# A state space scan whose steps take one state, four chunks and half of the tokens

## The chip, the cores and the metric

The kernel runs on one core of one Trainium2 chip. The metric is the time on the device in microseconds, from the first to the last instruction of the program and the little around them; runs of the same kernel are compared by their median. A core has four computing engines, each with a queue of its own that it works off in order: TensorE (PE in the profile, its weight loads PEld), VectorE (DVE), ScalarE (ACT) and GpSimd (POOL). They meet through semaphores alone. SBUF is the large memory on the chip; PSUM has eight banks of 512 fp32 columns on 128 partitions, and TensorE writes its results there. GpSimd works on SBUF only.

## What is computed

The program is a decoder of four layers, each with three sublayers, on 1024 tokens (4 sequences of 256) with 256 features. The change is in one of the twelve sublayers, the selective state space model of layer 2. After a projection to 512 features, a convolution and a softplus, it computes for each feature e and each of 16 states n, along the tokens l of a sequence:

```
A = -jnp.exp(A_log)
def step(h, inp):
    d_l, B_l, C_l, x_l = inp
    A_bar = jnp.exp(d_l[:, :, None] * A)
    h = h * A_bar + (d_l * x_l)[:, :, None] * B_l[:, None, :]
    y_l = jnp.einsum('ben,bn->be', h, C_l)
    return (h, y_l)
y_apply_D = y + x * W_D
y_skip = y_apply_D * _silu(skip)
return resid + y_skip @ W_out
```

The result goes through a residual sum and a layer norm, as each sublayer's does.

## The kernel before

The whole program is one function, `decoder`, which runs the twelve sublayers one after another. A sublayer is a row of blocks; in a block each engine has a list of instructions written out by hand, in this order and no other, and at a block's end the engines meet at a barrier. `l2_attn` is the sublayer of the change, and `l2_scan` its block.

Features lie on the partitions, in four chunks of 128; the 1024 tokens lie along the free dimension. `delta`, `x`, `gate` and `dx` (delta times x) are kept for all four chunks. `bc3` holds B and C of all 16 states, split so that a bf16 product gives them back at full precision. TensorE multiplies it with a column of `pick_bf`, which spreads one state's row of B or C over all 128 partitions, in PSUM.

A step of the scan is one state n and one pair of chunks: 2 pairs times 16 states are 32 steps. A step does this, for both chunks e of its pair, over all 1024 tokens:

- TensorE spreads the state's B over banks 0 and 1 (L1591) and its C over banks 2 and 3 (L1600).
- ScalarE copies B into SBUF, into one of two halves of `b_copy`, which lies in the memory of `xpad` (L1636), and makes the decays, exp(delta times -exp(A_log)), into `decay` (L1645). The first token of each sequence keeps a decay of 0, which is what restarts the recurrence.
- The drive is dx times B, into one of the four buffers of `drive`. VectorE makes that of the pair's first chunk, reading B in PSUM (L1660); GpSimd makes that of the second, reading `b_copy` (L1627). GpSimd waits for both scans of the step before, so that its product and a scan never run side by side.
- VectorE runs the recurrence with one scan instruction for each chunk (L1674), state from decay and drive, all three in SBUF. Then it multiplies each state with C in PSUM, the "weighing", into the buffer that held the drive (L1679).
- TensorE adds the weighed states up over the 16 states by multiplying them with the identity into banks 4 to 7 (L1581).

After the 16 states of a pair VectorE adds x times D to the sums (L1687) and multiplies with the gate (L1689). ScalarE's order in a step is decay, decay, copy of the next step's B. VectorE's is scan, scan, weighing, weighing, drive of the next step.

Of the kernel before, what the change touches and what calls it, by code (L numbers as in the profile page):

```python
# [15 lines left out]
ACT = mybir.ActivationFunctionType  # L16
# [5 lines left out]
P = 128  # L22
B, S, D = 4, 256, 256
T = B * S
# [1424 lines left out]
def l2_attn(k, w):  # L1449
# [7 lines left out]
    with ExitStack() as ctx:  # L1457
# [13 lines left out]
        decay, drive = k.sb(ctx, "l2_decay", [P, 2, T]), k.sb(ctx, "l2_drive", [P, 4, T])  # L1471
        state = k.sb(ctx, "l2_state", [P, 2, T])
# [71 lines left out]
        with nc.Block("l2_softplus") as block:  # L1544
# [9 lines left out]
            def _(dve):  # L1554
                for c in range(chunks):
# [8 lines left out]
        names = ("b_spread", "c_spread", "b_copied", "b_used", "driven", "decay_ready", "decay_used",  # L1564
                 "weighed", "summed")
        b_spread, c_spread, b_copied, b_used, driven, decay_ready, decay_used, weighed, summed = (
            k.sem("l2_" + n) for n in names)

        b_copy = xpad[:, :, :, :].rearrange("p c b t -> p (c b t)")[:, :2 * T].rearrange("p (n t) -> p n t", n=2)
        steps = [(pair, n) for pair in range(2) for n in range(states)]  # L1570
        by_batch = lambda t: t.rearrange("p (b t) -> p b t", b=B)
        yT = flat(area[0])
        with nc.Block("l2_scan") as block:
            @block.tensor
            def _(pe):
                def sums(i, e):

                    pe.wait_ge(weighed, 2 * i + e + 1)
                    _, n = steps[i]
                    for half in range(HALVES):  # L1580
                        last = nc.tensor.matmul(k.bank(4 + 2 * e + half), k.identity[:, :],  # L1581
                                                drive[:, (2 * i + e) % 4, half * HALF:(half + 1) * HALF],
                                                start=n == 0, stop=n == states - 1, skip_group_check=True)
                    last.then_inc(summed, 1)

                def spread_b(i):
                    n = steps[i][1]
                    if i:
                        pe.wait_ge(b_used, i)
                    for half in range(HALVES):  # L1590
                        last = nc.tensor.matmul(k.bank(half), pick_bf[:, n:n + 1].broadcast_to([96, P]),  # L1591
                                                bc3[:, half * HALF:(half + 1) * HALF], start=True, stop=True)
                    last.then_inc(b_spread, 1)

                def spread_c(i):
                    n = steps[i][1]
                    if i:
                        pe.wait_ge(weighed, 2 * i)
                    for half in range(HALVES):
                        last = nc.tensor.matmul(k.bank(2 + half), pick_bf[:, states + n:states + n + 1]  # L1600
                                                .broadcast_to([96, P]),
                                                bc3[:, half * HALF:(half + 1) * HALF], start=True, stop=True)
                    last.then_inc(c_spread, 1)

                spread_b(0)
                spread_c(0)
                for i in range(len(steps)):
                    if i + 1 < len(steps):
                        spread_b(i + 1)
                    if i == states:  # L1610
                        pe.wait_ge(k.sem("l2_gated"), 2)
                    sums(i, 0)
                    if i + 1 < len(steps):
                        spread_c(i + 1)
                    sums(i, 1)

            @block.gpsimd
            def _(pool):
                for i, (pair, n) in enumerate(steps):
# [855 lines left out]
```

## Time and profile before

| | us |
|---|---|
| median of 3 runs | 2290.28 (2287.39 to 2292.98) |
| the profiled execution | 2290.69 |
| its span, first to last instruction | 2288.9 |
| VectorE busy in the span | 1271.6 |
| GpSimd busy in the span | 253.6 |
| block `l2_scan`, first matmul to the next block's first | 670.1 to 943.5 |

A profile gives for each engine the time in which it worked, for each group of equal instructions their count and mean duration, and for each idle stretch what ended it. An engine that is idle costs nothing unless another one waits for it. So one looks first for the engine that is hardly idle in the stretch in question, then for what the others wait for.

### The profile page before, as it was taken

What the parts mean: (1) busy time and instruction counts of PE and PEld (TensorE: products, weight loads), DVE (VectorE), ACT (ScalarE), POOL (GpSimd) and SP (SyncE); (2) the same over time, 40 slices, a digit from 0 to 9 for tenths busy, and PEclk for the clock granted to TensorE, in tenths of its full rate; (3) what the DMA queues carried; (4) which work ended last, traced back from release to release, by engine and by line L of the source; (5) the groups of instructions that cost most, each with busy time, mean ns of one, the idle gap of its engine ahead of it and who ended that gap; (6) DMA issues with size and microseconds to landing.
All of it is one profiled execution on the core that took longest, in us unless ns stands there. A gap on an engine that the chain in (4) does not pass through costs nothing. (4 is left out here: it accounts for less than half of the span.)

```text
span 2288.9 us, 25404 instructions
## 1 busy us (share of the span) xinstructions
PE 1893.1 (83%) x8989; PEld 1106.2 (48%) x8990; DVE 1271.6 (56%) x2123; ACT 806.8 (35%) x1349; POOL 253.6 (11%) x256
## 2 busy tenths in 40 slices
PE   6899599844646666748999979989977999999998
PEld 4566246532312222435555553355645565555555
DVE  3457522467459999679999954434643222222224
ACT  2257211135354333127888832215621111111111
POOL 0100202021003322320000011110050000000000
PEclk9999799977778889875555579997997999999999
DMA  1100000110000000100000000000001323223220
GB/s 73 60 1 2 19 0 22 48 42 1 26 0 1 0 0 0 56 11 1 1 1 1 2 28 0 0 0 1 2 11 55 111 82 95 87 89 89 87 80 19
DMA packets 25002, 68.93 MB, mean 30 GB/s; under 512 B 3456, under 2 KB 10880, under 8 KB 23488
## 3 DMA queue, kind: packets, MB, share of 16 engines
q1 hardware_dynamic: 24896, 67.55, 9.3%
q8 instruction: 62, 1.02, 0.2%
q14 instruction: 44, 0.36, 0.1%
HBM read 66.23 MB, written 1.31 MB: 30 GB/s over the span
## 5 line engine op out<-in xcount | busy, mean ns | idle before, releaser
L2317 PE MATMUL psum<-XT,l3f_wgu 128*128 128x512 f32 x768 | 337.4, 592 | 0.0
L2359 DVE TENSOR_TENSOR l3f_h<-l3f_silu,psum 128x512 f32<-128x512 f32 x96 | 66.0, 688 | 363.1 <-ACT l3f_silu L2343 363.1
L2317 PEld LDWEIGHTS psum<-XT,l3f_wgu 128*128 128x128 f32 x768 | 145.9, 190 | 163.8 <-issue 161.3
L1581 PE MATMUL psum<-l_drive,consts 128*128 128x512 f32 x256 | 148.5, 710 | 92.3 <-DVE l_drive L1679 92.3
L2343 ACT ACTIVATE l3f_silu<-psum 128x512 f32<-128x512 f32 x96 | 57.3, 597 | 430.6 <-PE psum L2317 430.6
L2308 PE MATMUL psum<-l3f_wd,l3f_h 128*128 128x256 f32 x784 | 177.0, 379 | 0.0
L1903 ACT ACTIVATE l2x_rings<-psum,l2x_mx,l2x_q_s 128x1024 f32<-128x1024 f32 x128 | 154.2, 1205 | 47.1 <-DVE l2x_mx L1861 45.8
L2308 PEld LDWEIGHTS psum<-l3f_wd,l3f_h 128*128 128x128 f32 x784 | 149.0, 190 | 40.7 <-issue 23.0
L424 POOL TENSOR_TENSOR rstd<-var,minus_half 128x1 f32<-128x1 f32 x104 | 66.2, 637 | 914.0 <-DVE var L395 914.0
L1859 DVE TENSOR_REDUCE l2x_mx<-psum 128x1 f32<-128x1024 f32 x128 | 156.0, 1218 | 9.8 <-PE psum L1826 8.1
L1836 PEld LDWEIGHTS psum<-l2x_id,l2x_rings 128*128 128x128 f16 x1024 | 98.8, 141 | 126.0 <-DVE l2x_rings L1869 126.0
L1674 DVE TENSOR_TENSOR_SCAN l_state<-l_decay,l_drive 128x1024 f32<-128x1024 f32 x64 | 144.7, 2303 | 4.2 <-ACT l_decay L1645 1.2
L1836 PE MATMUL psum<-l2x_id,l2x_rings 128*128 128x128 f16 x1024 | 132.5, 311 | 16.3 <-DVE l2x_rings L1869 14.7
L1826 PE MATMUL psum<-l2x_kT,l2x_qT 48*128 48x512 bf16 x256 | 130.2, 612 | 3.9 <-ACT l2x_rings L1903 2.9
L343 ACT ACTIVATE XT<-psum 128x256 f32<-128x256 f32 x96 | 36.9, 384 | 263.6 <-PE psum L364 263.6
L1581 PEld LDWEIGHTS psum<-l_drive,consts 128*128 128x128 f32 x256 | 54.6, 224 | 155.3 <-DVE l_drive L1679 100.2
L924 DVE TENSOR_REDUCE mx<-psum 128x2 f32<-128x512 f32 (+1 forms) x128 | 79.0, 619 | 64.4 <-PE psum L856 63.8
L1627 POOL TENSOR_TENSOR l_drive<-l_area,l_xpad 128x1024 f32<-128x1024 f32 x32 | 75.8, 2369 | 271.3 <-ACT l_xpad L1636 173.0
L1912 ACT ACTIVATE l2x_rings<-psum 128x1024 bf16<-128x1024 f16 x96 | 97.6, 1018 | 0.0
L1869 DVE TENSOR_SCALAR l2x_rings<-l2x_rings 128x1024 f16<-128x1024 f32 x128 | 87.4, 683 | 0.9 <-ACT l2x_rings L1903 0.9
L1636 ACT ACTIVATE l_xpad<-psum 128x1024 f32<-128x1024 f32 x32 | 32.7, 1023 | 152.3 <-PE psum L1591 152.3
L364 PE MATMUL psum<-consts,X 128*128 128x128 f32 x192 | 44.8, 318 | 49.5 <-DVE X L399 49.5
(439 smaller groups left out, 3099.9 us busy)
## 6 DMA issues: line engine op xcount, KB each, us to landing
l3f_wgu<-in_expert_gu SPq DMA_DIRECT2D x48, 256.0 KB, 2.6
l3f_c_all<-token_weights SPq DMA_DIRECT2D x32, 384.0 KB, 4.2
l3f_c_all<-token_weights SPq DMA_DIRECT2D x32, 256.0 KB, 4.3
l3f_wd<-in_expert_down SPq DMA_DIRECT2D x48, 128.0 KB, 2.4
l3f_c_all<-token_weights SPq DMA_DIRECT2D x32, 128.0 KB, 4.2
arena<-in_pack SPq DMA_DIRECT2D x1, 3660.0 KB, 11.9
arena<-in_pack SPq DMA_DIRECT2D x1, 3277.0 KB, 10.4
arena<-in_pack SPq DMA_DIRECT2D x1, 2688.0 KB, 9.9
```

The lines of the kernel that those rows point to most:

```text
L924: nc.vector.tensor_reduce(mx[:, p % 4, :], two_heads(p), AX.X, ALU.max, negate=True)\
L1581: last = nc.tensor.matmul(k.bank(4 + 2 * e + half), k.identity[:, :], drive[:, (2 * i + e) % 4, half * HALF:(half + 1) * HALF], start=n == ...
L1627: nc.gpsimd.tensor_tensor(drive[:, (2 * i + 1) % 4, :], dx[:, 2 * pair + 1, :], b_copy[:, i % 2, :], ALU.mult).then_inc(driven, 1)
L1674: nc.vector.tensor_tensor_scan(state[:, e, :], decay[:, e, :], drive[:, (2 * i + e) % 4, :], 0.0, ALU.mult, ALU.add).then_inc(decay_used, 1)
L1826: last = nc.tensor.matmul(k.bank(2 * (i % 2) + half), qT[rows, h // 2, tile * P:(tile + 1) * P], kT[rows, h // 2, half * HALF:(half + 1) * ...
L1836: last = nc.tensor.transpose(k.bank(4 + u % 2).bitcast(F16)[:, c * P:(c + 1) * P], e16[:, u % 3, c * P:(c + 1) * P], f16_id[:, :])
L1859: k.link(dve, "dve_step", nc.vector.tensor_reduce(mx[:, i % 4, 0:1], k.psum[:, 2 * (i % 2):2 * (i % 2) + 2, :], AX.XY, ALU.max, negate=True))
L1869: nc.vector.tensor_scalar(e16[:, u % 3, :], e[:, u % 3, :], 255.0, 1024.0, ALU.mult, ALU.add).then_inc(rounded, 1)
L1903: nc.scalar.activation(e[:, i % 3, :], k.psum[:, 2 * (i % 2):2 * (i % 2) + 2, :].rearrange("p b t -> p (b t)"), ACT.Exp, bias=mx[:, i % 4, ...
L1912: nc.scalar.activation(pT[:, u % 3, :, :], k.bank(4 + u % 2).bitcast(F16) .rearrange("p (c t) -> p c t", c=TILES), ACT.Copy, bias=-1024.0) ...
L2308: last = nc.tensor.matmul(k.bank(4 + t // 2)[:, t % 2 * D:(t % 2 + 1) * D], h[:, slot % 2, t * P:(t + 1) * P], wd[:, slot, :], start=False ...
L2317: last = nc.tensor.matmul(k.bank(2 * half + n), wgu[:, slot, c, n * P:(n + 1) * P], k.XT[:, c, half * HALF:(half + 1) * HALF], start=c == ...
```

## The change

A step is now one state, all four chunks and half of the tokens (two sequences, 512 columns): 2 halves times 16 states, again 32 steps.

- Decays are written to PSUM, to banks 2 and 3 in turn; the tile `decay` in SBUF is gone. The scan reads its decay there. B has bank 0, C bank 1, and the four sums have banks 4 to 7.
- All four drives are made by GpSimd from `b_copy`, in eight buffers of 512 columns. GpSimd is one step ahead with them: it makes the drives of step i+1 and then weighs chunk 3 of step i.
- For that weighing C is copied into SBUF too, to `c_copy`, of which there is one. VectorE weighs chunks 0 to 2, still with C in PSUM, and waits for ScalarE's copy as well, since the two engines read the same bank.
- VectorE's order in a step is scan 0, scan 1, weighing 0, scan 2, weighing 1, scan 3, weighing 2. The D term is added at half time, in step 16, and at the end; the eight gate products all stand at the end.

On GpSimd's queue, in the block of the scan: `l2_area3` is dx, `l2_xpad` is the copy of B (at L1635 that of C). Before:

```order
L1617 UNCONDITIONAL_BRANCH [waits barrier_Pool_Activation_PE_DVE_SP_gather]
L1627 TENSOR_TENSOR l2_drive<-l2_area3,l2_xpad 128x1024 [waits l2_b_copied]
L1627 TENSOR_TENSOR l2_drive<-l2_area3,l2_xpad 128x1024 [waits l2_decay_used,l2_b_copied]
L1627 TENSOR_TENSOR l2_drive<-l2_area3,l2_xpad 128x1024 [waits l2_summed,l2_decay_used,l2_b_copied] x30
L1573 UNCONDITIONAL_BRANCH
```

The same place after the change:

```order
L1618 UNCONDITIONAL_BRANCH [waits barrier_Pool_Activation_PE_DVE_SP_gather]
L1626 TENSOR_TENSOR l2_drive<-l2_area3,l2_xpad 128x512 [waits l2_b_copied]
L1626 TENSOR_TENSOR l2_drive<-l2_area3,l2_xpad 128x512 x3
L1626 TENSOR_TENSOR l2_drive<-l2_area3,l2_xpad 128x512 [waits l2_b_copied]
L1626 TENSOR_TENSOR l2_drive<-l2_area3,l2_xpad 128x512 x3
L1635 TENSOR_TENSOR l2_drive<-l2_state,l2_xpad 128x512 [waits l2_scanned,l2_c_copied]
L1626 TENSOR_TENSOR l2_drive<-l2_area3,l2_xpad 128x512 [waits l2_summed,l2_b_copied]
L1626 TENSOR_TENSOR l2_drive<-l2_area3,l2_xpad 128x512 [waits l2_summed] x3
```

One product a step has become five: two rounds of four drives, the weighing of step 0, then four drives and a weighing in turn to the end.

On ScalarE's queue, from the block's start (`l2_area0` is delta, `l2_xpad<-psum` a copy of B or C). Before, L1636 is the copy of B and L1645 the decays:

```order
L1636 ACTIVATE l2_xpad<-psum 128x1024 [waits l2_b_spread]
L1645 ACT_TABLE_LOAD
L1645 ACTIVATE l2_decay<-l2_area0,l2_a_neg 128x4x255 x2
L1636 ACTIVATE l2_xpad<-psum 128x1024 [waits l2_b_spread]
L1645 ACTIVATE l2_decay<-l2_area0,l2_a_neg 128x4x255 [waits l2_decay_used] x2
L1636 ACTIVATE l2_xpad<-psum 128x1024 [waits l2_driven,l2_b_spread]
```

After the change L1644 is the copy of B, L1650 that of C, and L1657 the decays:

```order
L1644 ACTIVATE l2_xpad<-psum 128x512 [waits l2_b_spread] x2
L1657 ACT_TABLE_LOAD
L1657 ACTIVATE psum<-l2_area0,l2_a_neg 128x2x255 [waits l2_starts_cleared]
L1657 ACTIVATE psum<-l2_area0,l2_a_neg 128x2x255
L1650 ACTIVATE l2_xpad<-psum 128x512 [waits l2_c_spread]
L1657 ACTIVATE psum<-l2_area0,l2_a_neg 128x2x255 [waits l2_scanned] x4
L1650 ACTIVATE l2_xpad<-psum 128x512 [waits l2_weighed_by_pool,l2_c_spread]
L1657 ACTIVATE psum<-l2_area0,l2_a_neg 128x2x255 [waits l2_scanned] x2
L1644 ACTIVATE l2_xpad<-psum 128x512 [waits l2_driven,l2_b_spread]
L1657 ACTIVATE psum<-l2_area0,l2_a_neg 128x2x255 [waits l2_scanned] x2
```

The copy of the next step's B stands at the end of a step as before, now behind a copy of C that waits for GpSimd's weighing.

The diff, cut to the scan (the semaphores' names and the tiles' declarations are left out):

```diff
             @block.gpsimd
             def _(pool):
-                for i, (pair, n) in enumerate(steps):
+                def drives(i):
                     pool.wait_ge(b_copied, i + 1)
-                    if i:
-                        pool.wait_ge(decay_used, 2 * i)
-                    if i >= 2:
-                        pool.wait_ge(summed, 2 * i - 2)
-                    nc.gpsimd.tensor_tensor(drive[:, (2 * i + 1) % 4, :], dx[:, 2 * pair + 1, :],
-                                            b_copy[:, i % 2, :], ALU.mult).then_inc(driven, 1)
+                    half = steps[i][0]
+                    for c in range(chunks):
+                        if i >= 2:
+                            pool.wait_ge(summed, 4 * i - 7 + c)
+                        nc.gpsimd.tensor_tensor(drive[:, (4 * i + c) % 8, :], dx[:, c, half * HALF:(half + 1) * HALF],
+                                                b_copy[:, i % 2, :], ALU.mult).then_inc(driven, 1)
+
+                drives(0)
+                for i in range(len(steps)):
+                    if i < last_step:
+                        drives(i + 1)
+                    pool.wait_ge(c_copied, i + 1)
+                    pool.wait_ge(scanned, 4 * i + 4)
+                    nc.gpsimd.tensor_tensor(drive[:, (4 * i + by_pool_chunk) % 8, :], state[:, by_pool_chunk, :], c_copy,
+                                            ALU.mult).then_inc(by_pool, 1)
             @block.scalar
             def _(act):
                 def copy_b(i):
                     act.wait_ge(b_spread, i + 1)
                     if i >= 2:
-                        act.wait_ge(driven, i - 1)
-                    nc.scalar.activation(b_copy[:, i % 2, :], k.psum[:, 0:2, :].rearrange("p b t -> p (b t)"),
-                                         ACT.Copy).then_inc(b_copied, 1)
+                        act.wait_ge(driven, 4 * i - 4)
+                    nc.scalar.activation(b_copy[:, i % 2, :], b_bank, ACT.Copy).then_inc(b_copied, 1)
+
+                def copy_c(i):
+                    act.wait_ge(c_spread, i + 1)
+                    if i:
+                        act.wait_ge(by_pool, i)
+                    nc.scalar.activation(c_copy, c_bank, ACT.Copy).then_inc(c_copied, 1)
+
+                def decays(i, c):
+                    half, n = steps[i]
+                    if 4 * i + c >= 2:
+                        act.wait_ge(scanned, 4 * i + c - 1)
+                    source = delta[:, c, half * HALF:(half + 1) * HALF].rearrange("p (b t) -> p b t", b=2)
+                    nc.scalar.activation(decay_bank(c).rearrange("p (b t) -> p b t", b=2)[:, :, 1:], source[:, :, 1:],
+                                         ACT.Exp, scale=a_neg[:, c, n:n + 1]).then_inc(decay_ready, 1)
 
                 copy_b(0)
-                for i, (pair, n) in enumerate(steps):
-                    for e in range(2):
-                        if 2 * i + e >= 2:
-                            act.wait_ge(decay_used, 2 * i + e - 1)
...
-                    if i + 1 < len(steps):
+                copy_b(1)
+                act.wait_ge(k.sem("l2_starts_cleared"), 1)
+                for i in range(len(steps)):
+                    decays(i, 0)
+                    decays(i, 1)
+                    copy_c(i)
+                    decays(i, 2)
+                    decays(i, 3)
+                    if 1 <= i < last_step:
                         copy_b(i + 1)
             @block.vector
             def _(dve):
...
+                def scan(i, c):
+                    dve.wait_ge(driven, 4 * i + c + 1)
+                    if i and c == by_pool_chunk:
+                        dve.wait_ge(by_pool, i)
+                    elif i:
+                        dve.wait_ge(by_dve, 3 * i - 2 + c)
+                    dve.wait_ge(decay_ready, 4 * i + c + 1)
+                    nc.vector.tensor_tensor_scan(state[:, c, :], decay_bank(c), drive[:, (4 * i + c) % 8, :], 0.0,
+                                                 ALU.mult, ALU.add).then_inc(scanned, 1)
+
+                def weigh(i, c):
+                    dve.wait_ge(c_copied, i + 1)
+                    dve.wait_ge(scanned, 4 * i + c + 1)
+                    nc.vector.tensor_tensor(drive[:, (4 * i + c) % 8, :], state[:, c, :], c_bank,
+                                            ALU.mult).then_inc(by_dve, 1)
...
+                for i in range(len(steps)):
+                    scan(i, 0)
+                    scan(i, 1)
+                    if i == states:
+                        gate_half(0)
+                    weigh(i, 0)
+                    scan(i, 2)
+                    weigh(i, 1)
+                    scan(i, 3)
+                    weigh(i, 2)
+                gate_half(1)
```

TensorE's order in a step is now: sums of chunks 0 and 1, spread of the next step's C (after VectorE's third weighing and after ScalarE's copy), sum of chunk 2, spread of B two steps ahead, sum of chunk 3 (after GpSimd's weighing).

## Rows read from the trace of the kernel before

**Rows 1.** The page's first part: busy us, share, instructions of each engine.

```profile
PE 1893.1 (83%) x8989; PEld 1106.2 (48%) x8990; DVE 1271.6 (56%) x2123; ACT 806.8 (35%) x1349; POOL 253.6 (11%) x256
```

**Rows 2.** By stretch: busy us and instructions by engine, TensorE's clock, DMA.

```profile
740.00:760.00 20.00, 11.74 (x28) 4.28 (x25) 19.82 (x13) 9.33 (x9) 5.61 (x3) 0.91 0.00 0
```

**Rows 3.** Groups of lines in the scan block: busy us, mean ns, idle before.

```profile
L1581 PE MATMUL psum<-l_drive,consts 128*128 128x512 f32 x256 | 148.5, 710 | 92.3 <-DVE l_drive L1679 92.3
L1674 DVE TENSOR_TENSOR_SCAN l_state<-l_decay,l_drive 128x1024 f32<-128x1024 f32 x64 | 144.7, 2303 | 4.2 <-ACT l_decay L1645 1.2 <-issue 0.4
L1627 POOL TENSOR_TENSOR l_drive<-l_area,l_xpad 128x1024 f32<-128x1024 f32 x32 | 75.8, 2369 | 271.3 <-ACT l_xpad L1636 173.0 <-DVE l_state L1674 98.3
L1679 DVE TENSOR_TENSOR l_drive<-l_state,psum 128x1024 f32<-128x1024 f32 x64 | 74.4, 1203 | 0.0
L1645 ACT ACTIVATE l_decay<-l_area,l_a_neg 128x1020 f32<-128x1020 f32 x64 | 71.5, 1139 | 9.9 <-DVE l_state L1674 8.1
...
L1636 ACT ACTIVATE l_xpad<-psum 128x1024 f32<-128x1024 f32 x32 | 32.7, 1023 | 152.3 <-PE psum L1591 152.3
```

**Rows 4.** Timeline of one step: start, duration in us, engine, line, operation.

```profile
746.58 4.47 DVE L1674 TENSOR_TENSOR_SCAN l_state<-l_decay,l_drive 128x1024 f32<-128x1024 f32 x2
...
750.58 1.03 ACT L1636 ACTIVATE l_xpad<-psum 128x1024 f32<-128x1024 f32 x1 [6.28 <-PE psum L1591]
750.97 2.32 DVE L1679 TENSOR_TENSOR l_drive<-l_state,psum 128x1024 f32<-128x1024 f32 x2
751.50 2.17 ACT L1645 ACTIVATE l_decay<-l_area,l_a_neg 128x1020 f32<-128x1020 f32 x2
751.68 2.37 POOL L1627 TENSOR_TENSOR l_drive<-l_area,l_xpad 128x1024 f32<-128x1024 f32 x1 [6.07 <-ACT l_xpad L1636]
...
753.21 1.21 DVE L1660 TENSOR_TENSOR l_drive<-l_area,psum 128x1024 f32<-128x1024 f32 x1
...
754.51 4.47 DVE L1674 TENSOR_TENSOR_SCAN l_state<-l_decay,l_drive 128x1024 f32<-128x1024 f32 x2
```

**Rows 5.** Line L1435 of GpSimd: duration ns, lowest, median and highest.

```profile
L1435 POOL TENSOR_TENSOR l3x_h<-l3x_h,l3x_own x16: 1262/1267/1275, 1689.8 to 1711.1; 128x512 f32<-128x512 f32 x16
```

**Rows 6.** Timeline around the same line.

```profile
1689.76 12.32 POOL L1435 TENSOR_TENSOR l3x_h<-l3x_h,l3x_own 128x512 f32<-128x512 f32 x10 [12.25 <-DVE l3x_h L1425]
...
1701.70 0.69 DVE L1425 TENSOR_TENSOR l3x_h<-psum,l3x_gated 128x512 f32<-128x512 f32 x1 [1.02 <-ACT l3x_gated L1416]
```

**Rows 7.** Groups of lines on ScalarE, shapes apart, whole span.

```profile
L2194 ACT ACTIVATE l2f_silu<-l2f_t_up 128x512 f32<-128x512 f32 x10 | 6.3, 630 | 22.1 <-DVE l2f_t_up L2123 22.1
...
L1510 ACT ACTIVATE l_area<-psum 128x512 f32<-128x512 f32 x8 | 4.8, 597 | 8.6 <-PE psum L229 8.6
...
L276 ACT ACTIVATE l0x_qT<-psum,l0x_bq,consts 128x512 f32<-128x512 f32 x4 | 2.9, 774 | 6.1 <-PE psum L229 6.1
```

**Rows 8.** Products of 512 columns on VectorE, by tile l3f_h: duration ns.

```profile
L2359 DVE TENSOR_TENSOR l3f_h<-l3f_silu,psum x96: 686/687/689, 1777.3 to 2265.7; 128x512 f32<-128x512 f32 x96
L2363 DVE TENSOR_TENSOR l3f_h<-l3f_h,l3f_c_all x96: 691/691/692, 1778.0 to 2266.5; 128x512 f32<-128x512 f32 x96
```

**Rows 9.** Timeline where VectorE waits for GpSimd.

```profile
240.68 0.64 POOL L414 TENSOR_TENSOR R<-R,arena 128x256 f32<-128x256 f32 x1
241.42 0.42 DVE L389 SCALAR_TENSOR_TENSOR R<-R,psum 128x256 f32<-128x256 f32 x1 [1.53 <-POOL R L414]
```

**Rows 10.** Timeline at the scan block's start and end.

```profile
670.08 1.01 PE L1591 MATMUL psum<-l_bc,l_pick 96*128 96x512 bf16 x2 [21.09 <-PEq L1544]
...
672.17 1.28 ACT L1645 ACT_TABLE_LOAD   x1
672.23 2.36 POOL L1627 TENSOR_TENSOR l_drive<-l_area,l_xpad 128x1024 f32<-128x1024 f32 x1 [91.25 <-ACT l_xpad L1636]
...
941.92 1.22 DVE L1689 TENSOR_TENSOR l_area<-l_area 128x1024 f32<-128x1024 f32 x1
...
943.46 8.62 PE L355 MATMUL psum<-arena,l_area 128*128 128x256 f32 x32 [2.89 <-PEq L1573]
```

More of the change, by code:

```diff
@@ L1470, in l2_attn @@
         a_neg = k.sb(ctx, "l2_a_neg", [P, chunks, states])
-        decay, drive = k.sb(ctx, "l2_decay", [P, 2, T]), k.sb(ctx, "l2_drive", [P, 4, T])
-        state = k.sb(ctx, "l2_state", [P, 2, T])
+        drive, state = k.sb(ctx, "l2_drive", [P, 8, HALF]), k.sb(ctx, "l2_state", [P, chunks, HALF])
         def finish(dve):
@@ L1575, in _ @@
             def _(pe):
[L1576 to L1584, printed above, removed]
@@ L1586, in spread_b @@
-                def spread_b(i):
-                    n = steps[i][1]
-                    if i:
[L1589 to L1603, printed above, removed]
+                def spread_b(i):
+                    if i:
+                        pe.wait_ge(b_copied, i)
+                    half, n = steps[i]
+                    nc.tensor.matmul(b_bank, pick_bf[:, n:n + 1].broadcast_to([96, P]),
+                                     bc3[:, half * HALF:(half + 1) * HALF], start=True, stop=True).then_inc(b_spread, 1)
@@ new lines, in spread_c, with sums @@
+                def spread_c(i):
+                    if i:
+                        pe.wait_ge(c_copied, i)
+                        pe.wait_ge(by_dve, 3 * i)
+                    half, n = steps[i]
+                    nc.tensor.matmul(c_bank, pick_bf[:, states + n:states + n + 1].broadcast_to([96, P]),
+                                     bc3[:, half * HALF:(half + 1) * HALF], start=True, stop=True).then_inc(c_spread, 1)
+                def sums(i, c):
+                    if c == by_pool_chunk:
+                        pe.wait_ge(by_pool, i + 1)
+                    else:
+                        pe.wait_ge(by_dve, 3 * i + c + 1)
+                    n = steps[i][1]
+                    if i == states:
+                        pe.wait_ge(gated, c + 1)
+                    nc.tensor.matmul(sum_bank(c), k.identity[:, :], drive[:, (4 * i + c) % 8, :], start=n == 0,
+                                     stop=n == states - 1, skip_group_check=True).then_inc(summed, 1)
@@ new lines, in _ @@
+                for i in range(len(steps)):
+                    scan(i, 0)
+                    scan(i, 1)
+                    if i == states:
+                        gate_half(0)
[5 more added lines that the diff above has]
+                gate_half(1)
+                dve.wait_ge(gated, HALVES * chunks)
+                for half in range(HALVES):
+                    cols = slice(half * HALF, (half + 1) * HALF)
+                    for c in range(chunks):
+                        nc.vector.tensor_tensor(yT[:, c, cols], yT[:, c, cols], gate[:, c, cols], ALU.mult)
```

80 lines of the change are left out of this document (28 added, 52 removed).

## The prediction, made before the kernel ran

> **What bounds the kernel now.** The span is 2288.9 us and VectorE is busy in 56% of it [rows 1], which says nothing of one stage, so I went to the stage that the diff touches. In the table by stretch, 20 us inside the scan show VectorE busy for 19.82, TensorE for 11.74, ScalarE for 9.33, GpSimd for 5.61 [rows 2]: VectorE sets the pace. The groups of lines say what it does: 64 scans of 1024 columns at 2303 ns and 64 state-times-C products at 1203, with 1.2 us of waiting for a decay in all [rows 3]. The timeline shows one step: two scans at 746.58, two weighings at 750.97, a drive of 1.21 at 753.21, the next scans at 754.51, so 7.93 us for two chunks of 1024 columns [rows 4]. Consecutive VectorE instructions overlap: two of 1.20 us fill 2.32, so one costs its duration less 0.08. GpSimd makes the other drive in 2369 ns and sits idle for 271 us around it [rows 3].
>
> **VectorE's work after the change.** There are again 32 steps, each of 4 chunks of 512 columns: the same columns, but the drives leave VectorE, and one weighing in four too. A product of 512 columns costs 687 ns [rows 8], so a scan of 512 is about (2303-171)/2+171 = 1.24 us, 171 being what is left of a product's 687 at no columns when 1024 cost 1203. Less overlap, four scans and three weighings are 4 x 1.16 + 3 x 0.61 = 6.47 us a step against 7.93. That the scan reads its decay from PSUM has no row; a product with a PSUM operand costs 687 and one with both in SBUF 691 [rows 8], so I take no difference. If VectorE still set the pace, 32 x 1.46 = 47 us would go. I hold that it no longer does.
>
> **The new ring.** Follow GpSimd and ScalarE through one step, by their orders in the section on the change. GpSimd: drives(i+1), four products, then its weighing of step i. ScalarE: decays(i,0), decays(i,1), copy_c(i), decays(i,2), decays(i,3), copy_b(i+1). There are two waits between them: copy_c(i) overwrites the only c_copy, so it waits for GpSimd's weighing of step i-1; drives(i+1) read the b_copy that copy_b(i+1) makes, and that stands at the end of ScalarE's step, behind copy_c(i). So: weighing i-1 on GpSimd, copy_c(i), two decays, copy_b(i+1), four drives, weighing i. Nothing in this ring overlaps anything else in it, and b_copy's second buffer doesn't help, because copy_b(i+1) can't be issued ahead of copy_c(i). In step 0 the ring is open (copy_b(0) and copy_b(1) both stand ahead of the loop); it closes with copy_c(1).
>
> Its length, term by term:
> copy_c and copy_b, 512 columns out of PSUM: 597 ns each [rows 7], 1.19 us.
> Two exponentials of 510 columns with a scale read from a tile. 1020 columns cost 1139 ns [rows 3]; copies of 1024 and 512 columns cost 1023 and 597 [rows 3, 7], so 510 columns less save 0.42: 0.71 us each, 1.42. The output is now PSUM, for which no row exists. Bounds: 597 ns, a copy out of PSUM, and 774, with two operands from tiles [rows 7]. A 512-column function from SBUF at 630 ns [rows 7] is nearest, plus the pointer that it lacks, so I keep 0.71.
> Overlap of ScalarE's four: the copy at 750.58 lasts 1.03 and the decay behind it starts at 751.50 [rows 4], 0.10 each time, so minus 0.30.
> ScalarE to GpSimd: the copy ends at 751.61, GpSimd starts at 751.68 [rows 4]: 0.07.
> Five GpSimd products of 512 columns: 1267 ns each [rows 5]; ten in a row fill 12.32 us, so 1.23 from one start to the next [rows 6]: 4 x 1.23 + 1.27 = 6.19.
> GpSimd to ScalarE has no row. GpSimd to VectorE: end at 241.32, start at 241.42 [rows 9]: 0.10.
> Sum: 1.19 + 1.42 - 0.30 + 0.07 + 6.19 + 0.10 = 8.67 us a lap, against 7.93 now.
>
> Does anything in the ring wait for something outside it? decays(i,2) and (i,3) wait for scans (i,0) and (i,1), whose drives were made before the weighing of i-1, and VectorE, with 6.47 us of work in 8.67, has them done some 2 us before copy_c(i) starts. GpSimd's weighing wants scan(i,3): copy_c(i) ends, then a weighing, a scan, a weighing, a scan, 3.6 us, so that is ready 4.3 us after copy_c(i) began, while GpSimd comes to it at about 7.3. TensorE spreads C as soon as VectorE's third weighing is over, about 4 us ahead of copy_c; it makes as many sums as before and half the spreads, and its clock is out of the ring. The sums of the step behind, which free the drive buffers, lie a step ahead of need. The gating of the first half now stands in VectorE's step 16, four operations of about 0.7 us, and falls into the 2.2 us that VectorE waits there anyway, with at most 1 us over, inside the 3 us of slack before GpSimd's weighing. I cost it at nothing; without that cover it would be 1 us, once.
>
> **The sum.** Start: the first spread is at 670.08 as now [rows 10]. GpSimd's first product starts now at 672.23 [rows 10], and the spread and the copy ahead of it are half as wide, so at 671.4. It then runs nine products, 8 x 1.23 + 1.27 = 11.1, to 682.5; the table load of 1.28 us [rows 10] hides there. copy_c(1) starts at 682.6. Thirty laps later copy_c(31) starts at 682.6 + 30 x 8.67 = 942.7. Tail: the copy 0.6, weighing, scan, weighing, scan 3.6, GpSimd's weighing 0.1 + 1.3, the last sum 0.9 (the mean is 0.71 [rows 3]; the rest is an allowance for the lower clock after an idle stretch), the last D term 0.7, then the eight gate products of 512 columns which stand behind all of it, 7 x 0.61 + 0.69 = 5.0: 954.9. Now the last one ends at 943.14 and the next matmul starts at 943.46 [rows 10], 0.32 later: 955.2 against 943.5, **11.7 us more**. (Now the tail has only the last pair of chunks to gate, two products of 1.22 us [rows 10]; the other two ran in the middle.) Outside the block the code is the same. The profiled execution took 2290.69 us, 1.8 over its span, and the median of the runs is 2290.28, so the two bases agree within 0.4: 2290.7 + 11.7 = **2302.4 us**.
>
> A rule that speaks against this change: a product of 512 columns costs 1267 ns on GpSimd [rows 5] and 687 on VectorE [rows 8], and each one on GpSimd is a piece of the ring. The Trainium skill says the same in GPSIMD Engine Reference, § 4.1 Engine selection: elementwise work on a tile belongs on VectorE, GpSimd being about twice as slow with two inputs. By that rule the fourth weighing would have stayed where it was: a lap of 7.44 with VectorE at 7.08, and the sum 2302.4 - 30 x 1.23 = 2266.
>
> **The rivals.**
> *The busy sums decide.* Suppose that I misread the order and GpSimd and ScalarE do run side by side. Then VectorE's 6.47 us a step decide, with GpSimd's 6.15 just under: 30 x (6.47 - 8.67) = -66 us, so 2236. For it: each engine alone has room. Against it: both waits stand in the code and a queue is in order. It decides from the point where copy_b(i+1) no longer waits for copy_c(i). Chance 0.08.
> *The ring is there, but cheaper.* It takes 0.39 us less a lap (8.28) to come out even. Two exponentials at 0.60 into PSUM give 8.45, 2296; with crossings at half their price as well 8.36, 2293, within 0.2% of no change. Chance of ending within 0.2%: 0.10. The Trainium skill (ScalarE: Activation LUTs, § Step-by-step: what each stage is for) has it that ScalarE writes PSUM faster than SBUF, without a figure. Reading PSUM rather than SBUF is worth 33 ns here [rows 7]; twice that a lap would make the sum 2300.
> *The ring, dearer.* Exponentials at 0.77, each crossing 0.05 more: 8.89, 2309; 1 or 2 us more if TensorE comes at the lower clock into the next stage after the longer stretch of VectorE work. Part of the forecast.
> *GpSimd is held up by the scans.* In the kernel before no GpSimd product runs beside a scan: each starts after both have ended, by its wait on them [rows 4]. After, scans run beside the drives throughout. Rows that exclude a cost exist only for a VectorE product with one operand in PSUM: at 1701.70 it runs beside GpSimd's and that takes its usual 1267 [rows 5, 6]. If half of the 4.6 us of scans a step held GpSimd up, the lap would be 11.0 and the time 2290.7 + 11.7 + 30 x 2.3 = 2371. The Trainium skill (SBUF — State Buffer, § Who interferes with whom) says that a VectorE instruction with two inputs in SBUF contends with GpSimd's reads and one with a single input there doesn't; by that rule the decay's move to PSUM takes just this cost away. Chance 0.08, most of it against.
>
> **How the numbers follow.** Forecast (a lap of 8.43 to 9.0): 0.74, 2302.4, its own range 2295 to 2313. Cheaper ring 0.10, busy sums 0.08, held up 0.08. A measurement of this kernel can tell 0.2%, 4.6 us, from no change: faster is a lap under 8.13, slower one over 8.43. Faster 0.09, same 0.10, slower 0.81. The range leaves out the two far rivals (0.16) and takes in the cheap ring and some dearness: 2290 to 2318.
>
> **What would show it.** In the profile after: copy_c of one step to that of the next 8.7 us; VectorE's first weighing of a step waits about 2 us for ScalarE, some 65 us in all; copy_c waits for GpSimd in 30 of 32; the first drive of each step waits about 2.3 us for copy_b; GpSimd busy about 160 x 1.27 = 203 us in the scan, VectorE down to some 215. I am wrong if GpSimd's products take over 1.3 us beside scans, if VectorE shows no idle time between its second scan and first weighing, or if the decays into PSUM are far from 0.71.

## The result, and the profile after

| | before | after |
|---|---|---|
| median of 5 runs | 2290.28 us | 2303.57 us |
| lowest and highest | 2287.39, 2293.05 | 2299.25, 2306.57 |
| span of the profiled execution | 2288.9 | 2301.8 |
| scan block, first spread of B to the next block's first matmul | 273.4 | 284.3 |
| all the rest of the span | 2015.5 | 2017.5 |

The ratio is 1.0056, with a 95% interval of 1.0039 to 1.0073: slower, and clear of noise. The forecast was 2302.4 us. Of the 12.9 us in the span, 10.9 lie in the scan block and 2.0 in the rest. Where a spread of runs below looks wide, some of them were disturbed on the chip; the experiments are therefore read by the spans of their undisturbed profiled executions and by the length of the scan block in them.

The page's first part answers to [rows 1]: VectorE has lost 47 us of work and GpSimd gained 121, and the program is longer.

```profile
PE 1905.4 (83%) x8925; PEld 1097.1 (48%) x8926; DVE 1224.9 (53%) x2196; ACT 822.9 (36%) x1445; POOL 374.4 (16%) x384
```

In the scan block the groups of lines answer to [rows 3] (busy us, mean ns, then idle time before them and its releasers):

```profile
L1626 POOL TENSOR_TENSOR l_drive<-l_area,l_xpad 128x512 f32<-128x512 f32 x128 | 158.0, 1266 | 164.5 <-ACT l_xpad L1644 164.5
L1685 DVE TENSOR_TENSOR_SCAN l_state<-psum,l_drive 128x512 f32<-128x512 f32 x128 | 152.6, 1213 | 4.5 <-ACT psum L1657 4.5
L1657 ACT ACTIVATE psum<-l_area,l_a_neg 128x510 f32<-128x510 f32 x128 | 85.5, 686 | 42.4 <-DVE l_state L1685 42.4
L1691 DVE TENSOR_TENSOR l_drive<-l_state,psum 128x512 f32<-128x512 f32 x96 | 64.2, 669 | 62.4 <-ACT l_xpad L1650 62.4
...
L1635 POOL TENSOR_TENSOR l_drive<-l_state,l_xpad 128x512 f32<-128x512 f32 x32 | 40.4, 1262 | 4.5 <-DVE l_state L1685 4.5
L1650 ACT ACTIVATE l_xpad<-psum 128x512 f32<-128x512 f32 x32 | 19.1, 596 | 110.1 <-POOL l_drive L1635 110.1
L1644 ACT ACTIVATE l_xpad<-psum 128x512 f32<-128x512 f32 x32 | 18.7, 584 | 8.3 <-PE psum L1581 8.3
```

Each idle time stands with its cause. VectorE waits 62.4 us for the copy of C (L1650), the copy of C 110.1 us for GpSimd's weighing (L1635), and GpSimd's drives 164.5 us for the copy of B (L1644; 90 of them lie ahead of the block). Three engines wait for each other, and none is busy all the time: that is what a ring looks like. The timeline of one step answers to [rows 4] (start, duration, engine, line):

```profile
752.36 0.58 ACT L1644 ACTIVATE l_xpad<-psum 128x512 f32<-128x512 f32 x1
753.03 4.94 POOL L1626 TENSOR_TENSOR l_drive<-l_area,l_xpad 128x512 f32<-128x512 f32 x4 [2.47 <-ACT l_xpad L1644]
...
757.92 1.26 POOL L1635 TENSOR_TENSOR l_drive<-l_state,l_xpad 128x512 f32<-128x512 f32 x1
...
759.28 0.60 ACT L1650 ACTIVATE l_xpad<-psum 128x512 f32<-128x512 f32 x1 [3.66 <-POOL l_drive L1635]
759.77 1.29 ACT L1657 ACTIVATE psum<-l_area,l_a_neg 128x510 f32<-128x510 f32 x2
759.91 0.69 DVE L1691 TENSOR_TENSOR l_drive<-l_state,psum 128x512 f32<-128x512 f32 x1 [2.19 <-ACT l_xpad L1650]
...
761.00 0.58 ACT L1644 ACTIVATE l_xpad<-psum 128x512 f32<-128x512 f32 x1
761.66 4.94 POOL L1626 TENSOR_TENSOR l_drive<-l_area,l_xpad 128x512 f32<-128x512 f32 x4 [2.47 <-ACT l_xpad L1644]
...
767.91 0.60 ACT L1650 ACTIVATE l_xpad<-psum 128x512 f32<-128x512 f32 x1 [3.66 <-POOL l_drive L1635]
```

Read it from 759.28 on: copy of C, two decays, copy of B at 761.00, four drives from 761.66, GpSimd's weighing at 766.55 (left out), the next copy of C at 767.91. The lap is 8.63 us.

### The profile page after: what moved, and what is told of

Its sections match the earlier page's. It is cut to its first block and busy times, and to the rows that moved or that the text cites. A ratio compares the mean times of both kernels' runs of the same rounds, so it can differ in the third digit from the quotient of the medians.

```text
span 2301.8 us, 25766 instructions
## 1 busy us (share of the span) xinstructions
PE 1905.4 (83%) x8925; PEld 1097.1 (48%) x8926; DVE 1224.9 (53%) x2196; ACT 822.9 (36%) x1445; POOL 374.4 (16%) x384
## 5 line engine op out<-in xcount | busy, mean ns | idle before, releaser
L1601 PE MATMUL psum<-l_drive,consts 128*128 128x512 f32 x256 | 172.4, 786 | 80.0 <-POOL l_drive L1635 60.7
L1626 POOL TENSOR_TENSOR l_drive<-l_area,l_xpad 128x512 f32<-128x512 f32 x128 | 158.0, 1266 | 164.5 <-ACT l_xpad L1644 164.5
L1685 DVE TENSOR_TENSOR_SCAN l_state<-psum,l_drive 128x512 f32<-128x512 f32 x128 | 152.6, 1213 | 4.5 <-ACT psum L1657 4.5
L1657 ACT ACTIVATE psum<-l_area,l_a_neg 128x510 f32<-128x510 f32 x128 | 85.5, 686 | 42.4 <-DVE l_state L1685 42.4
L1691 DVE TENSOR_TENSOR l_drive<-l_state,psum 128x512 f32<-128x512 f32 x96 | 64.2, 669 | 62.4 <-ACT l_xpad L1650 62.4
L414 POOL TENSOR_TENSOR R<-X,arena 128x256 f32<-128x256 f32 x24 | 16.5, 692 | 471.8 <-SPq L347 471.8
```

What stands on the lines that cost most here:

```text
L1601: nc.tensor.matmul(sum_bank(c), k.identity[:, :], drive[:, (4 * i + c) % 8, :], start=n == 0, stop=n == states - 1, skip_group_check=True) ...
L1626: nc.gpsimd.tensor_tensor(drive[:, (4 * i + c) % 8, :], dx[:, c, half * HALF:(half + 1) * HALF], b_copy[:, i % 2, :], ALU.mult).then_inc(d ...
L1657: nc.scalar.activation(decay_bank(c).rearrange("p (b t) -> p b t", b=2)[:, :, 1:], source[:, :, 1:], ACT.Exp, scale=a_neg[:, c, n:n + 1]). ...
L1685: nc.vector.tensor_tensor_scan(state[:, c, :], decay_bank(c), drive[:, (4 * i + c) % 8, :], 0.0, ALU.mult, ALU.add).then_inc(scanned, 1)
```

## Experiments

All are edits of the changed kernel unless said otherwise. The theory is the ring of the prediction; the rivals stand in each expectation.

### One wait of the ring taken away by a second buffer

```diff
-        c_copy = padded[:, 2 * HALF:3 * HALF]
+        c_copy = padded[:, 2 * HALF:4 * HALF].rearrange("p (n t) -> p n t", n=2)
...
-                    if i:
-                        act.wait_ge(by_pool, i)
-                    nc.scalar.activation(c_copy, c_bank, ACT.Copy).then_inc(c_copied, 1)
+                    if i >= 2:
+                        act.wait_ge(by_pool, i - 1)
+                    nc.scalar.activation(c_copy[:, i % 2, :], c_bank, ACT.Copy).then_inc(c_copied, 1)
```

> The changed kernel with a second buffer for ScalarE's copy of C, so that the copy of C of step i waits for GpSimd's weighing of step i-2 and no longer for that of step i-1. Ring theory: the wait that closes the ring is gone, VectorE sets the pace with 4 scans at 1.14 us and 3 weighings at 0.58 from start to start in the changed kernel's timeline, 6.30 us a step instead of 8.63; 30 x 2.33 = 70 us less, about 2234 to 2240. Rival, GpSimd is simply too slow with five products a step and many small hand-overs: the second buffer takes no work away, so the step stays over 8 us and the time within 5 us of 2303.6.

Measured: median 2247.21 us, ratio to before 0.9853 (0.9777 to 0.9929), span 2246.9, scan block 227.8. No work was taken away and 56 us of the block went, so the rival falls: GpSimd with five products a step isn't too slow. But the block is 13.5 us longer than the theory had it (284.3 - 70 = 214.3), and the waits say where most of that lies (waiting engine and line, what it waited for, us in total, times, the longest):

```profile
PE psum L1601 <- POOL l_drive L1635: 37.4, 29, 2.2
ACT l_xpad L1650 <- PE psum L1589: 37.1, 31, 2.2
...
DVE l_drive L1691 <- ACT l_xpad L1650: 8.8, 14, 0.7
```

VectorE still waits 8.8 us for the copy of C. That copy no longer waits for GpSimd, but 37.1 us for TensorE's spread of C (L1589). In the timeline:

```profile
759.80 4.42 PE L1601 MATMUL psum<-l_drive,consts 128*128 128x512 f32 x6 [2.19 <-POOL l_drive L1635]
...
764.02 0.54 PE L1589 MATMUL psum<-l_bc,l_pick 96*128 96x512 bf16 x1
...
764.60 0.60 ACT L1650 ACTIVATE l_xpad<-psum 128x512 f32<-128x512 f32 x1 [2.18 <-PE psum L1589]
...
765.23 0.69 DVE L1691 TENSOR_TENSOR l_drive<-l_state,psum 128x512 f32<-128x512 f32 x1 [0.71 <-ACT l_xpad L1650]
```

TensorE's queue stood still until 759.80, behind the sum of chunk 3, which waits for GpSimd's weighing; six matmuls later the spread starts at 764.02, the copy at 764.60, and VectorE has waited 0.71 us. The ring was cut and a longer path came up behind it. From one weighing of chunk 0 to the next it is 7.05 us here (758.18 to 765.23), against the 6.30 of the theory. The run on TensorE's late sum, below, tests this and shows what makes up the rest.

### One decay moved out of the ring

```diff
                     decays(i, 2)
-                    decays(i, 3)
                     if 1 <= i < last_step:
                         copy_b(i + 1)
+                    decays(i, 3)
```

> The changed kernel with ScalarE's copy of the next B moved ahead of the fourth decay, all waits as they are. Ring theory: exactly one exponential leaves the ring, 0.69 us less 0.10 of overlap, so a step of 8.04 us instead of 8.63 and 2303.6 - 30 x 0.59 = 2286. Rival, GpSimd or the hand-overs set the pace: same work and same hand-overs, so no change within 2 us.

Measured: scan block 266.4 us against 284.3, 17.8 less where 17.7 were expected. The median is 2284.15 us (2279.09 to 2318.32) and the ratio to before 1.0022 (0.9963 to 1.0082), too wide to tell it from no change, so the whole time decides nothing here. The span, 2279.9, is 21.9 us shorter than the changed kernel's; 4.1 of these lie outside the block, where nothing was edited, and have no cause that a run shows. The copy of C comes at

```profile
752.74 0.60 ACT L1650 ACTIVATE l_xpad<-psum 128x512 f32<-128x512 f32 x1 [3.06 <-POOL l_drive L1635]
...
760.77 0.60 ACT L1650 ACTIVATE l_xpad<-psum 128x512 f32<-128x512 f32 x1 [3.06 <-POOL l_drive L1635]
...
768.79 0.60 ACT L1650 ACTIVATE l_xpad<-psum 128x512 f32<-128x512 f32 x1 [3.06 <-POOL l_drive L1635]
```

8.03 us apart, the lap that the theory gave (8.04). The order of two independent instructions on ScalarE is worth 0.6 us a step, though ScalarE is busy for less than half of the time. This is the sharpest evidence for the ring: nothing was removed, an exponential was only moved out of the ring, and the step is shorter by its length less the overlap.

### The fourth weighing back on VectorE

```diff
-                    pool.wait_ge(c_copied, i + 1)
-                    pool.wait_ge(scanned, 4 * i + 4)
-                    nc.gpsimd.tensor_tensor(drive[:, (4 * i + by_pool_chunk) % 8, :], state[:, by_pool_chunk, :], c_copy,
-                                            ALU.mult).then_inc(by_pool, 1)
...
-                    copy_c(i)
...
-                    dve.wait_ge(c_copied, i + 1)
+                    dve.wait_ge(c_spread, i + 1)
...
                     weigh(i, 2)
+                    weigh(i, 3)
```

TensorE's waits follow this, and its spread of the next C now stands behind the sum of chunk 2 (left out).

> The changed kernel with the fourth weighing back on VectorE, which reads C in PSUM; no copy of C in SBUF, GpSimd makes the four drives alone. Ring theory: ScalarE no longer waits for GpSimd's weighing, so there is no ring; VectorE sets the pace with 4 x (1.14 + 0.58) = 6.88 us a step, 2303.6 - 30 x 1.75 = 2251. As the prediction had it (the ring stays and loses one product): 7.4 us a step and 2266. Rival, the chain from copy of B to four drives bounds by itself (2 copies and decays, 5 us of drives): over 7.5 us a step, over 2270.

Measured: median 2253.78 us, ratio 0.9836 (0.9815 to 0.9857), span 2253.5, block 234.4. The groups of its scan block:

```profile
L1621 POOL TENSOR_TENSOR l_drive<-l_area,l_xpad 128x512 f32<-128x512 f32 x128 | 158.5, 1271 | 153.0 <-ACT l_xpad L1635 153.0
L1673 DVE TENSOR_TENSOR_SCAN l_state<-psum,l_drive 128x512 f32<-128x512 f32 x128 | 152.6, 1214 | 4.5 <-ACT psum L1648 4.5
...
L1679 DVE TENSOR_TENSOR l_drive<-l_state,psum 128x512 f32<-128x512 f32 x128 | 82.9, 669 | 0.0
```

VectorE waits for nothing but the first decay (4.5 us): it sets the pace, at 6.85 us a step (scans at 700.57, 707.42 and 714.27), with one more product a step than in the changed kernel and a block 50 us shorter. The rival, over 7.5 us a step, falls. The change's idea to give GpSimd a share of the weighing bought 0.58 us a step on VectorE and paid for it with a wait of 2.2.

### The same with the decays in SBUF

The kernel with two buffers for C, and this:

```diff
+        decay = k.sb(ctx, "l2_decay", [P, 2, HALF])
...
-        b_bank, c_bank, decay_bank, sum_bank = k.bank(0), k.bank(1), lambda c: k.bank(2 + c % 2), lambda c: k.bank(4 + c)
+        b_bank, c_bank, decay_bank, sum_bank = k.bank(0), k.bank(1), lambda c: decay[:, c % 2, :], lambda c: k.bank(4 + c)
```

> The kernel with two buffers for C, and the decays in SBUF as before the change, so that every scan has two inputs in SBUF beside GpSimd's products. If scans with two SBUF inputs and GpSimd's reads exclude each other (the Trainium skill, SBUF - State Buffer, section Who interferes with whom): 4 x 1.14 + 5 x 1.23 = 10.7 us a step, about 2236 + 32 x 4.4 = 2377, with GpSimd's products or the scans much longer in the trace. If they do not contend: 6.3 us a step and within 3 us of the version with decays in PSUM.

Measured: median 2358.39 us, ratio 1.0329 (1.0244 to 1.0413), span 2343.4 against 2246.9 with the decays in PSUM. By tile, the durations (lowest, median, highest, ns):

```profile
L1627 POOL TENSOR_TENSOR l_drive<-l_area,l_xpad x128: 1253/2182/2195, 671.2 to 980.0; 128x512 f32<-128x512 f32 x128
L1686 DVE TENSOR_TENSOR_SCAN l_state<-l_decay,l_drive x128: 1192/1650/2273, 674.5 to 984.4; 128x512 f32<-128x512 f32 x128
...
L1636 POOL TENSOR_TENSOR l_drive<-l_state,l_xpad x32: 1260/2184/2193, 685.6 to 985.7; 128x512 f32<-128x512 f32 x32
```

A product of GpSimd that takes 1267 ns alone has a median of 2182, and a scan of 1.2 us goes up to 2.27. In the changed kernel, with the decays in PSUM, the same products stay at 1253 to 1277 ns beside scans. In the version with two buffers the place of the decays is thus worth about 96 us of span. What it is worth in the changed kernel itself, with one buffer for C, no run shows. The Trainium skill (SBUF — State Buffer, § Who interferes with whom) says that a VectorE instruction with two inputs in SBUF contends with a GpSimd instruction that reads SBUF, and calls this an exclusive lock. The trace agrees that they contend, and with which operands: the weighings, with C in PSUM, are no longer than in the changed kernel (658 ns on average, 669 there). Exclusion for whole durations would have given 10.7 us a step and about 2377 us; one step here takes from 755.14 to 764.95, 9.81, so some 0.9 us of a step still overlaps. Whether that is the start and end of each instruction, no run tells:

```profile
755.14 2.18 POOL L1636 TENSOR_TENSOR l_drive<-l_state,l_xpad 128x512 f32<-128x512 f32 x1
...
757.29 7.71 POOL L1627 TENSOR_TENSOR l_drive<-l_area,l_xpad 128x512 f32<-128x512 f32 x4
...
760.13 3.79 DVE L1686 TENSOR_TENSOR_SCAN l_state<-l_decay,l_drive 128x512 f32<-128x512 f32 x2
...
764.95 2.19 POOL L1636 TENSOR_TENSOR l_drive<-l_state,l_xpad 128x512 f32<-128x512 f32 x1
```

### The kernel before, with GpSimd beside the scans

```diff
                     pool.wait_ge(b_copied, i + 1)
-                    if i:
-                        pool.wait_ge(decay_used, 2 * i)
```

> The kernel before the change, without GpSimd's wait for both scans of the step before; its buffer is still guarded by the sums. In 18 of 32 steps that wait was what GpSimd waited for, so in these the product now runs beside a scan with both inputs in SBUF. If the two exclude each other (the Trainium skill, SBUF - State Buffer, section Who interferes with whom): scans held up by 1 to 2 us each in those steps, 18 to 36 us more, 2308 to 2326, with single scans of over 3 us in the trace. If not: GpSimd's product is off the path and nothing changes, 2290.

Measured: ratio 1.0022 (1.0012 to 1.0033), median 2294.45: 4 us slower, not 18 to 36. The contention is there, but mostly on the side that has time:

```profile
L1672 DVE TENSOR_TENSOR_SCAN l_state<-l_decay,l_drive 128x1024 f32<-128x1024 f32 x64 | 149.5, 2378 | 4.2 <-ACT l_decay L1643 1.2 <-issue 0.4
...
L1625 POOL TENSOR_TENSOR l_drive<-l_area,l_xpad 128x1024 f32<-128x1024 f32 x32 | 92.6, 2892 | 259.6 <-ACT l_xpad L1634 259.6
```

Against [rows 3] the 32 products of GpSimd rise from 2369 to 2892 ns on average, 17 us, off the path; the 64 scans from 2303 to 2378, 4.8 us, and these are the 4 us of the result. My expectation had the scan pay in each of 18 steps; most of the time it was the product, started while a scan was under way, that took longer (up to 3.9 us), and only single scans did (up to 4.4).

### TensorE's late sum

The kernel with two buffers for C, with the sum of chunk 3 taken out of the end of a step (its semaphore is now its own, `summed_last`):

```diff
                 for i in range(len(steps)):
+                    if i == states:
+                        sums(i - 1, by_pool_chunk)
                     sums(i, 0)
+                    if i and i != states:
+                        sums(i - 1, by_pool_chunk)
                     sums(i, 1)
...
                         spread_b(i + 2)
-                    sums(i, 3)
+                sums(last_step, by_pool_chunk)
```

> The version with two buffers for C, with TensorE's sum of chunk 3 (which waits for GpSimd) issued behind the next step's sum of chunk 0 instead of at the step's end. In the version with two buffers VectorE still waits 8.8 us for the copy of C, and that copy waits 37 us for TensorE's spread, which is queued behind that sum. Theory, the rest of the shortfall is TensorE's queue: most of the 8.8 us go, about 8 us less than 2247.2, so 2239, with VectorE's waits for the copy of C under 2 us. Rival, the copy is late for TensorE's own work at a lower clock or for ScalarE's order: within 2 us of 2247.

Measured: median 2235.70 us, ratio 0.9760 (0.9741 to 0.9779), block 217.1. Its groups:

```profile
L1694 DVE TENSOR_TENSOR_SCAN l_state<-psum,l_drive 128x512 f32<-128x512 f32 x128 | 154.3, 1232 | 4.5 <-ACT psum L1666 4.5
...
L1700 DVE TENSOR_TENSOR l_drive<-l_state,psum 128x512 f32<-128x512 f32 x96 | 65.5, 682 | 0.0
```

VectorE's weighing (L1700) waits 0.0 us. So TensorE's queue was 10.7 of the 13.5 us of shortfall (227.8 to 217.1), and VectorE is again the engine that sets the pace, as it was before the change, now in 217 us instead of 273. That is more than the 8.8 us of waiting, and more than the 8 that I expected: a weighing that has waited also loses its overlap of about 0.1 us with the scan before it, 14 times (an estimate). The 2.8 us that remain over the theory's 214.3 are in sight too. The D terms at half time, a term that the expectation for two buffers left out, stand in VectorE's line:

```profile
777.44 2.05 DVE L1710 SCALAR_TENSOR_TENSOR l_area<-l_area,arena,psum 128x512 f32<-128x512 f32 x3
780.16 0.75 DVE L1710 SCALAR_TENSOR_TENSOR l_area<-l_area,arena,psum 128x512 f32<-128x512 f32 x1 [0.68 <-PE psum L1602]
780.83 0.68 DVE L1700 TENSOR_TENSOR l_drive<-l_state,psum 128x512 f32<-128x512 f32 x1
```

They take it from 777.44 to 780.83, 3.4 us. In the changed kernel they fell into VectorE's wait and cost nothing; once VectorE sets the pace they are paid in full.

### The block's two ends

The kernel with two buffers for C, and:

```diff
+                nc.scalar.activation(d1[:, 0:1], d1[:, 1:2], ACT.Exp)
...
+                for c in range(1, chunks):
+                    nc.gpsimd.tensor_tensor(yT[:, c, :HALF], yT[:, c, :HALF], gate[:, c, :HALF], ALU.mult)
...
-                for half in range(HALVES):
-                    cols = slice(half * HALF, (half + 1) * HALF)
-                    for c in range(chunks):
-                        nc.vector.tensor_tensor(yT[:, c, cols], yT[:, c, cols], gate[:, c, cols], ALU.mult)
+                for c in range(1, chunks):
+                    nc.vector.tensor_tensor(yT[:, c, HALF:], yT[:, c, HALF:], gate[:, c, HALF:], ALU.mult)
+                nc.vector.tensor_tensor(yT[:, 0, :], yT[:, 0, :], gate[:, 0, :], ALU.mult)
```

> The version with two buffers for C, with two changes at the block's ends: three of the four gate products of the first half go to GpSimd, which is idle there, and a tiny exponential at the end of the block before loads ScalarE's table ahead of time. Tail: VectorE's 4.9 us of gate products become about 3.1; but products with two inputs in SBUF run on both engines at once there, and if they exclude each other the tail is no shorter. Start: the first scan 1.3 us earlier, which helps only if VectorE and not GpSimd holds the first steps back. 2243 without exclusion, 2246 with it.

Measured: median 2242.19 us, ratio 0.9791 (0.9773 to 0.9808); block 223.7 against 227.8, 4.1 less. At the tail both engines multiply at once, with both operands in SBUF:

```profile
889.03 4.16 POOL L1639 TENSOR_TENSOR l_area<-l_area 128x512 f32<-128x512 f32 x3
...
891.10 3.25 DVE L1717 TENSOR_TENSOR l_area<-l_area 128x512 f32<-128x512 f32 x3
894.27 1.21 DVE L1718 TENSOR_TENSOR l_area<-l_area 128x1024 f32<-128x1024 f32 x1
```

GpSimd's three take 4.16 us where 3.73 is usual (2 x 1.23 + 1.27), VectorE's three 3.25 where 2 x 0.61 + 0.69 = 1.91 is. They contend, and VectorE's share of the tail is 4.4 us for 4.9. At the start the first scan comes 3.2 us after the first spread for 4.6. That makes 1.9 of the 4.1; the remaining 2.2 lie in the laps, 1.6 of them as shorter waits of VectorE for the copy of C (7.2 us for 8.8), for a cause that no run shows. The time lands at the 2243 that I had given for no contention, although the rows show contention: here the time alone would have led to the wrong reading.

### All together

> Two buffers for C, the late sum of chunk 3, and the two changes at the ends, together. If TensorE's queue was the rest of the shortfall: about 2236. If not: 2243.

Measured: median 2233.53 us (2231.92 to 2260.75), ratio 0.9789 (0.9712 to 0.9866), span 2233.2, block 214.2. By the times it can't be told from the version with two buffers and the late sum, 2235.70, whose block is 217.1. Both beat the kernel before by 2.4% and the changed one by 3%.

## Why the prediction was right

**The bound.** The step that carried it was that two waits and two in-order queues make a ring, and that the ring and not the busiest engine sets the lap. The two experiments that leave the work alone (a second buffer, one decay moved) show it: 56 and 18 us of the block.

**The lap, by its terms.** Forecast 8.67 us, measured 8.63. Copies 597 and 584 ns for 597 twice. An exponential into PSUM 689 for 710; in the version with two buffers its mean is 688 into PSUM and 717 into SBUF, so the destination is worth 29 ns. The Trainium skill (ScalarE: Activation LUTs, § Step-by-step: what each stage is for) says that PSUM is the faster one, and this agrees. GpSimd's five 6.15 for 6.19. ScalarE to GpSimd 0.09 for 0.07 (752.94 to 753.03), GpSimd to ScalarE 0.10 as borrowed from VectorE. ScalarE's four, from the start of the copy of C to the end of the copy of B, fill 2.30 us (759.28 to 761.58) for 2.31, overlaps included.

**Start and tail.** The second copy of C starts 12.5 us after the first spread, as worked out; from the last copy of C to the next block it is 13.0 us for 12.5. The D terms of the first half, put at four operations of 0.7 us, take VectorE 3.4 us from 809.40 on, but the laps round them are 8.64 and 8.62 us: they cost nothing, as forecast. The block is 284.3 us for 285.1.

**The rest of the program.** I had cost it at nothing and kept 1 or 2 us for TensorE's clock among the dearer cases. It took 2.0, so the forecast's nearness owes something to luck: 0.8 us too much in the block and 2.0 too little outside leave it 1.2 us short in all. The clock can be looked at in the first two stretches of 4 us from the next block's first matmul, before and after (busy us of PE, PEld, DVE, ACT, POOL, then the granted clock):

```profile
943.46:947.46 4.00, 4.00 (x12) 3.33 (x13) 0.51 (x2) 0.00 (x0) 0.00 (x0) 0.63 0.00 0
947.46:951.46 4.00, 4.00 (x20) 3.50 (x19) 2.67 (x10) 0.00 (x0) 1.06 (x2) 1.00 0.00 0
```

```profile
953.43:957.43 4.00, 4.00 (x10) 3.19 (x11) 0.21 (x1) 0.00 (x0) 0.00 (x0) 0.50 0.00 0
957.43:961.43 4.00, 4.00 (x16) 3.37 (x15) 1.88 (x7) 0.00 (x0) 0.55 (x1) 0.78 0.00 0
```

A clock of 0.50 is the lower of TensorE's two levels, 1.2 GHz, and 1.00 the upper, 2.4. TensorE comes into the block after 6.02 us of idleness instead of 2.89, because the eight gate products all stand at the end, and its first 32 matmuls take 10.00 us instead of 8.62. It is tempting to call that 1.4 of the 2.0, and the longer idleness its cause. The runs contradict both. With one decay moved, TensorE comes in after 6.03 us as well and the same 32 matmuls take 8.68; in the kernel before without GpSimd's wait it comes in after 2.96 and they take 10.17. And the loss doesn't last: the 32 matmuls of the block behind take 8.83 us from 975.98 on, against 9.95 from 964.63 on in the kernel before, so that the changed kernel, 9.97 us late at 953.43, is 10.24 late at 984.65. Where the 2.0 us arise is open; in the experiments the rest of the program took from 2013.5 to 2019.7 us.

**What would show it.** Forecast and found: VectorE's wait for the copy of C some 65 us, 62.4; the copy of C waiting for GpSimd in 30 steps, 31; the first drive's wait 2.3, 2.47; GpSimd's work in the block 203 us, 198.4; VectorE's 215, 216.

**Where it was wrong.** VectorE's step was put at 6.47 us. A scan of 512 columns is 1.21 us, not 1.24, and a weighing 0.66, not 0.69, and start to start a step is 4 x 1.14 + 3 x 0.58 = 6.30; off the path, so the error cost nothing. The sum for leaving the fourth weighing on VectorE, 2266 with a lap of 7.44, was wrong in kind: without GpSimd's weighing there is no copy of C and no ring, VectorE sets the pace, and it took 2253.8. And what follows once the ring is cut, TensorE's queue behind the late sum, was in no part of the prediction; the first experiment found it.

**The rivals.** *The busy sums decide* is false for the changed kernel and true for the version with the second buffer and the late sum: it was right on how much was to be had (2236, measured 2235.7) and wrong on the condition, since cutting the ring alone gave 2247. The 0.3 us between the two numbers is luck: the laps are 6.25 us and not 6.47, and the D terms, 3.4, and the rest of the program, 2.6 over the kernel before, fill the gap up. *Held up by the scans*: GpSimd's products beside scans take 1267 ns, as alone. The cost that it feared is there with the decays in SBUF: 9.81 us a step in the version with two buffers, where half a hold-up on top of the ring would have been 11.0.

## What to carry to other kernels

Before summing busy times, write down for each in-order queue what each instruction waits for, and look for a path that comes back to itself one step later: its length is the lap, however idle the engines on it are. A single buffer that is filled by one engine for another closes such a path; a second buffer here was worth 56 us, and moving one instruction out of the path 18. After cutting a ring look at once for what is late next: an instruction with a late input (TensorE's sum) blocks what stands behind it in its queue, and work that was hidden in a wait of the ring (the D terms, 3.4 us) has to be paid again.

## What the runs showed of the hardware

- In the changed kernel a scan of 512 columns with its decay in PSUM and its drive in SBUF runs beside a GpSimd product of two SBUF operands with no cost to be seen on either (the scan at 762.31, beside drives, 1.22 us, as the one at 760.59, while GpSimd is idle; products 1267 ns, as alone). In the version with the late sum single scans take up to 1.26. With both inputs in SBUF, scans take up to 2.27 us and the products mostly 2.18. In the kernel before without its wait the bill was 17 us on GpSimd's side and 4.8 on VectorE's.
- An exponential of 510 columns with a scale from a tile takes 688 ns into PSUM and 717 into SBUF (means, in the version with two buffers and its twin with the decays in SBUF).
- From 690 to 840 us, in stretches of 30 us, the kernel with the fourth weighing on VectorE had a granted clock of 1.00 in four of five, with TensorE busy for 20 to 21 us of 30; the changed kernel had 0.78 to 0.89 with 18.5 to 22, for fewer matmuls (44 and 47 against 36 and 36 in the first two). Busy time alone doesn't tell the clock here, since the same matmuls are busy for longer at a lower one (the sums 786 ns on average in the changed kernel, 643 in the other). What does, no run here tells. The first lines are the kernel with the weighing on VectorE, the second the changed one:

```profile
690.00:720.00 30.00, 20.70 (x44) 6.30 (x44) 30.00 (x36) 14.23 (x22) 21.91 (x18) 1.00 0.00 1
720.00:750.00 30.00, 20.70 (x47) 6.72 (x46) 30.00 (x37) 14.02 (x22) 22.42 (x19) 1.00 0.00 1
```

```profile
690.00:720.00 30.00, 22.01 (x36) 7.52 (x36) 22.54 (x25) 14.02 (x23) 20.13 (x18) 0.78 0.00 1
720.00:750.00 30.00, 18.53 (x36) 5.82 (x34) 22.53 (x25) 11.73 (x19) 22.59 (x19) 0.89 0.00 0
```
